# Gated products split between VectorE and GpSimd, and a maximum taken across partitions over PE

**Profiler page.** How to read it: one execution, slowest core, us unless ns; L and a number is a source line. 1 busy time by engine, 2 the same in 40 slices (tenths; PEclk the granted TensorE clock), 3 DMA queues, 4 the chain that set the end, 5 groups by cost and what they waited for, 6 DMA issues and landing times. The chain is left out here.

```text
span 1183.6 us, 29498 instructions
## 1 busy us (share of the span) xinstructions
PE 1046.9 (88%) x8239; PEld 718.2 (61%) x8239; DVE 948.6 (80%) x2999; ACT 767.3 (65%) x1930; POOL 359.4 (30%) x1154
## 2 busy tenths in 40 slices
PE   5999999997799999500999999999999999899998
PEld 4667777775444444200787555555555555799997
DVE  2998889887377699898535799999899997777774
ACT  2787878786434399896332688787877778444442
POOL 1135555553000000000001444444454553433430
PEclk9999999999799999855999999999999999899999
DMA  5111111110000046582000100000000000000000
GB/s 213 42 55 41 54 40 53 40 40 1 1 0 0 1 155 210 186 249 89 32 1 0 44 1 0 0 0 2 2 1 0 0 0 2 11 27 23 27 27 32
DMA packets 23724, 50.22 MB, mean 42 GB/s; under 512 B 3536, under 2 KB 8688, under 8 KB 23664
## 3 DMA queue, kind: packets, MB, share of 16 engines
q1 hardware_dynamic: 23520, 48.72, 12.7%
q10 hardware_dynamic: 144, 0.79, 0.2%
HBM read 32.72 MB, written 16.78 MB: 42 GB/s over the span
## 5 line engine op out<-in xcount | busy, mean ns | idle before, releaser
L1903 PE MATMUL down_out<-ffn_down,x_all 128*128 128x256 f32 x312 | 71.3, 390 | 72.4 <-ACT x_all L1887 72.1
L1903 PEld LDWEIGHTS down_out<-ffn_down,x_all 128*128 128x128 f32 x312 | 59.5, 195 | 84.3 <-ACT x_all L1887 73.8
L1167 PE MATMUL layer_pj<-ffn_gate,layer_xT 128*128 128x384 f32 x256 | 99.7, 512 | 1.4 <-ACT layer_xT L1243 1.4
L343 PE MATMUL patch_hy<-patch_w_patch,patch_patches 128*128 128x256 f32 x384 | 91.5, 390 | 6.9 <-DMA patch_patches<-in_patches 6.9
L1554 PE MATMUL wide_prod<-x_all,ffn_gate 128*128 (+1 forms) x192 | 86.8, 610 | 0.7 <-ACT x_all L1587 0.7
L343 PEld LDWEIGHTS patch_hy<-patch_w_patch,patch_patches 128*128 128x128 f32 x384 | 72.9, 197 | 16.1 <-DMA patch_w_patch<-in_w_patch 6.9
L1554 PE MATMUL wide_prod<-x_all,ffn_up 128*128 (+1 forms) x192 | 82.6, 592 | 0.0
L1249 ACT ACTIVATE layer_probs<-layer_sc 128x512 f32<-128x512 f32 x128 | 69.5, 595 | 1.9 <-PE layer_sc L1189 0.4
L1343 POOL TENSOR_TENSOR layer_sumsq<-layer_sumsq,layer_half_eps 128x20 f32<-128x20 f32 x64 | 18.3, 286 | 159.9 <-ACT layer_guess L1286 159.9
L1593 ACT COPY gate<-wide_prod 128x512 f32 (+1 forms) x48 | 28.1, 586 | 57.4 <-PE wide_prod L1554 57.4
L1554 PEld LDWEIGHTS wide_prod<-x_all,ffn_up 128*128 128x128 f32 x192 | 36.5, 190 | 45.9 <-issue 44.5
(11 more groups left out here) (278 smaller groups left out, 3004.9 us busy)
## 6 DMA issues: line engine op xcount, KB each, us to landing
patch_patches<-in_patches SPq DMA_DIRECT2D x32, 384.0 KB, 3.1
up_rows_dram<-wide_magic_x SPq DMA_DIRECT2D x48, 256.0 KB, 2.0
x_all<-up_rows_dram SPq DMA_DIRECT2D x24, 512.0 KB, 4.5
out<-experts_result SPq DMA_DIRECT2D x32, 128.0 KB, 1.7
patch_w_patch<-in_w_patch ACTq DMA_DIRECT2D x1, 768.0 KB, 5.9
patch_ffn_raw<-in_ffn_gate SPq DMA_DIRECT2D x1, 768.0 KB, 6.9
patch_ffn_raw<-in_ffn_up SPq DMA_DIRECT2D x1, 768.0 KB, 8.3
patch_ffn_raw<-in_ffn_down SPq DMA_DIRECT2D x1, 768.0 KB, 9.6
```

The source lines that it names most:

```text
L343: mm = pe.matmul(hy[:, 0:D], patches[:, s, c], w_patch[:, c], start=c == 0, stop=c == PC - 1)
L1167: mm = pe.matmul(pj[:, 0:QKV], xT[:, s, c], w_qkv[late][:, c], start=c == 0, stop=c == KC - 1)
L1903: mm = pe.matmul(out[:, s, 0:D], whole[:, s, c], w_down[:, c], start=c == 0, stop=c == FC - 1)
```

**Starting point.**

| what | value |
|---|---|
| time, median of 3 (lowest to highest) | 1187.41 us (1185.7 to 1188.51) |
| the profiled execution: time, span | 1185.38 us, 1183.6 us |
| busy share of the span: PE, VectorE, ScalarE, GpSimd | 88%, 80%, 65%, 30% |
| 501 to 557 us (mix stage): PE, VectorE, ScalarE, GpSimd busy | 0, 54.63, 48.47, 0 us |
| the same stretch: share of the DMA engines, data moved | 0.55, 169 GB/s |
| 560 to 632 us (down stage): PE, VectorE, ScalarE busy | 69.65, 31.86, 25.46 us |
| join in the mix and down stages: VectorE's wait for GpSimd | 0.48 and 0.49 us |
| an earlier stage's join over PE: PE's first matmul starts, VectorE reads the spread value | 311.95, 313.01 us |
| VectorE rounds one tile of 768 values a partition (line 1930) | 614 ns |
| SyncE's fetch of 512 KB of up rows, issue to landing, median | 4.5 us |

**Reference program.**

```python
def act_qdq(x):
    qmax = 2.0 ** (ACT_BITS - 1) - 1.0
    scale = jnp.maximum(jnp.max(jnp.abs(x)) / qmax, 1e-12)
    return jnp.clip(jnp.round(x / scale), -qmax - 1.0, qmax) * scale
...
up = act_qdq(x @ lpbq_dequant(w_up).T)
gate = act_qdq(x @ lpbq_dequant(w_gate).T)
sig = fixed_qdq_u16(jax.nn.sigmoid(gate))
gate = act_qdq(gate * sig)
o = act_qdq(gate * up)
return o @ lpbq_dequant(w_down).T
```

**Modification.** In the mix stage the chunks 3, 4 and 5 of each unit are rounded by ScalarE to 32-bit integers in place and multiplied in place by GpSimd; VectorE still takes the maximum of them, reading integers. Chunks 0, 1 and 2 stay with int16 and VectorE, and the gate rows of chunk 1 are rounded by VectorE instead of ScalarE (4 of the 48 roundings). Chunks are taken in the order 0, 3, 1, 4, 2, 5, and SyncE's fetches wait in the same order. The loops are written out. In the down stage the maximum is joined by a transpose on PE, a reduction on VectorE and a matmul with ones in place of GpSimd's all-reduce, and each rounding is two instructions, one for the f32 half and one for the integer half. Declarations are left out of the diff.

```diff
...
         up_rows = keep["up_back"]
         up_int = sb("up_int", [P, 3, UNIT], I16)
         gate_int = sb("gate_int", [P, 3, UNIT], I16)
+        gate_whole, up_whole = gate[:].bitcast(I32), up_rows.bitcast(I32)
         top = sb("top", [P, 8])
         scale_steps, up_ready = sem("scale_steps"), sem("up_ready")
-        gate_ready, mixed = sem("gate_ready"), sem("mixed")
+        gate_ready, own_gate_ready, mixed = sem("gate_ready"), sem("own_gate_ready"), sem("mixed")
+        whole_ready, pool_mixed = sem("whole_ready"), sem("pool_mixed")
         loaded = keep["up_loaded"]
+        ORDER = (0, 3, 1, 4, 2, 5)
+        OWN = 1
         block = ctx.enter_context(nc.Block())
 
         @block.sync
         def _(sp):
             for u in range(1, UNITS):
-                for oc in range(FC):
-                    sp.wait_ge(up_ready, FC * (u - 1) + oc + 1)
+                for oc in ORDER:
+                    if oc < HALF:
+                        sp.wait_ge(up_ready, HALF * (u - 1) + oc + 1)
+                    else:
+                        sp.wait_ge(pool_mixed, HALF * (u - 1) + oc - HALF + 1)
                     sp.dma_start(up_rows[:, oc], keep["up_dram"][:, oc, u * UNIT:(u + 1) * UNIT]).then_inc(loaded[oc], 16)
 
         @block.gpsimd
         def _(pool):
             pool.wait_ge(scale_steps, 2)
             nc.gpsimd.partition_all_reduce(top[:, 2:4], top[:, 0:2], P, MAX_ALL).then_inc(scale_steps, 1)
+            for u in range(UNITS):
+                for oc in range(HALF, FC):
+                    piece = gate_whole[:, oc, u * UNIT:(u + 1) * UNIT]
+                    pool.wait_ge(whole_ready, 2 * (HALF * u + oc - HALF + 1))
+                    nc.gpsimd.tensor_tensor(piece, piece, up_whole[:, oc], ALU.mult).then_inc(pool_mixed, 1)
 
         @block.scalar
         def _(act):
             act.wait_ge(scale_steps, 9)
 
-            def step(u, i, s, has, late):
-                for oc in range(FC):
-                    wait_for(act, loaded[oc], 16 * (u + 1))
-
-                    wait_for(act, mixed, FC * u + oc - 2)
-                    nc.scalar.activation(up_int[:, oc % 3], up_rows[:, oc], ACT.Copy, scale=sc[:, 5:6]).then_inc(up_ready, 1)
-                    nc.scalar.activation(gate_int[:, oc % 3], gate[:, oc, bass.ds(u * UNIT, UNIT)], ACT.Copy,
-                                         scale=sc[:, 4:5]).then_inc(gate_ready, 1)
-
-            over(act, step, (UNITS,), 0, 2)
+            def convert(u, oc):
+                own = gate[:, oc, u * UNIT:(u + 1) * UNIT]
+                act.wait_ge(loaded[oc], 16 * (u + 1))
+                if oc < HALF:
+                    wait_for(act, mixed, HALF * (u - 1) + oc + 1)
+                    nc.scalar.activation(up_int[:, oc], up_rows[:, oc], ACT.Copy, scale=sc[:, 5:6]).then_inc(up_ready, 1)
+                    if oc != OWN:
+                        nc.scalar.activation(gate_int[:, oc], own, ACT.Copy, scale=sc[:, 4:5]).then_inc(gate_ready, 1)
+                else:
+                    nc.scalar.activation(up_whole[:, oc], up_rows[:, oc], ACT.Copy, scale=sc[:, 5:6]).then_inc(whole_ready, 1)
+                    nc.scalar.activation(gate_whole[:, oc, u * UNIT:(u + 1) * UNIT], own, ACT.Copy, scale=sc[:, 4:5]).then_inc(whole_ready, 1)
+
+            for u in range(UNITS):
+                for oc in ORDER:
+                    convert(u, oc)
 
         @block.vector
         def _(dve):
...
             nc.vector.tensor_tensor(sc[:, 5:6], top[:, 0:1], sc[:, 0:1], ALU.mult).then_inc(scale_steps, 1)
             dve.wait_ge(scale_steps, 9)
 
+            def own_gate(u):
+                wait_for(dve, mixed, HALF * (u - 1) + OWN + 1)
+                nc.vector.tensor_scalar(gate_int[:, OWN], gate[:, OWN, u * UNIT:(u + 1) * UNIT], sc[:, 4:5], None,
+                                        ALU.mult).then_inc(own_gate_ready, 1)
+
             def product(u, oc):
-                wait_for(dve, up_ready, FC * u + oc + 1)
-                wait_for(dve, gate_ready, FC * u + oc + 1)
-                nc.vector.tensor_tensor(gate[:, oc, bass.ds(u * UNIT, UNIT)], gate_int[:, oc % 3], up_int[:, oc % 3],
-                                        ALU.mult).then_inc(mixed, 1)
+                dve.wait_ge(up_ready, HALF * u + oc + 1)
+                if oc == OWN:
+                    dve.wait_ge(own_gate_ready, u + 1)
+                else:
+                    dve.wait_ge(gate_ready, (HALF - 1) * u + (1 if oc < OWN else 2))
+                nc.vector.tensor_tensor(gate[:, oc, u * UNIT:(u + 1) * UNIT], gate_int[:, oc], up_int[:, oc], ALU.mult).then_inc(mixed, 1)
 
             def peak(u, oc):
-                wait_for(dve, mixed, FC * u + oc + 1)
-                nc.vector.tensor_reduce(keep["out_peaks"][:, oc, bass.ds(u, 1)], gate[:, oc, bass.ds(u * UNIT, UNIT)],
+                if oc < HALF:
+                    dve.wait_ge(mixed, HALF * u + oc + 1)
+                else:
+                    dve.wait_ge(pool_mixed, HALF * u + oc - HALF + 1)
+                nc.vector.tensor_reduce(keep["out_peaks"][:, oc, u:u + 1],
+                                        (gate if oc < HALF else gate_whole)[:, oc, u * UNIT:(u + 1) * UNIT],
                                         AX.X, ALU.max, apply_absolute_value=True)
 
-            def step(u, i, s, has, late):
-                for oc in range(FC):
-                    if has(0):
-                        product(u, oc)
-
-                    if oc and has(0):
-                        peak(u, oc - 1)
-                    if not oc and has(1):
-                        peak(u - 1, FC - 1)
-
-            over(dve, step, (UNITS,), 1, 2)
+            for u in range(UNITS):
+                own_gate(u)
+                product(u, 0)
+                if u:
+                    peak(u - 1, 4)
+                    peak(u - 1, 5)
+                product(u, 1)
+                peak(u, 0)
+                product(u, 2)
+                peak(u, 1)
+                peak(u, 3)
+                peak(u, 2)
+            peak(UNITS - 1, 4)
+            peak(UNITS - 1, 5)
 
 
 LATE_TILES = 6
+HALF = FC // 2
 
 
 def down_phase(nc, keep, ahead, constants):
...
 
         @block.gpsimd
         def _(pool):
-            pool.wait_ge(scale_steps, 1)
-            nc.gpsimd.partition_all_reduce(top[:, 1:2], top[:, 0:1], P, MAX_ALL).then_inc(scale_steps, 1)
             nc.gpsimd.memset(constants["rms_eps"][:], RMS_EPS)
             nc.gpsimd.memset(constants["half_eps"][:], RMS_EPS / 2)
             nc.gpsimd.memset(constants["three_halves"][:], 1.5)
...
 
         @block.tensor
         def _(pe):
+            pe.wait_ge(scale_steps, 1)
+            pe.transpose(kv[0:1, 0:P], top[:, 0:1], identity[:, :]).then_inc(top_turned, 1)
+            pe.wait_ge(row_ready, 2)
+            pe.matmul(kv[:, P:P + 1], row[0:1, 0:P], row[0:1, P:P + 1], start=True, stop=True).then_inc(top_spread, 1)
+
             def step(n, i, s, has, late):
                 wait_for(pe, whole_ready, n + 1)
                 wait_for(pe, added, n - 1)
...
         def _(dve):
 
             nc.vector.tensor_reduce(top[:, 0:1], keep["out_peaks"][:], AX.XY, ALU.max).then_inc(scale_steps, 1)
+            nc.vector.memset(row[0:1, 0:P], 1.0).then_inc(row_ready, 1)
+            dve.wait_ge(top_turned, 1)
+            nc.vector.tensor_reduce(row[0:1, P:P + 1], kv[0:1, 0:P], AX.X, ALU.max).then_inc(row_ready, 1)
+            dve.wait_ge(top_spread, 1)
+            nc.vector.tensor_copy(top[:, 1:2], kv[:, P:P + 1]).then_inc(scale_steps, 1)
             dve.wait_ge(scale_steps, 2)
             nc.vector.tensor_scalar(top[:, 2:3], top[:, 1:2], sc[:, 6:7], sc[:, 7:8], ALU.mult, ALU.mult).then_inc(scale_steps, 1)
             dve.wait_ge(scale_steps, 3)
...
 
             def round_out(n, s):
                 wait_for(dve, whole_ready, n - 1)
-                nc.vector.tensor_scalar(magic[:, s], gate[:, :, bass.ds(n * TILE, TILE)], sc[:, 9:10], MAGIC,
-                                        ALU.mult, ALU.add).then_inc(rounded, 1)
+                for k, of in enumerate((gate, gate_whole)):
+                    part = slice(k * HALF, (k + 1) * HALF)
+                    ins = nc.vector.tensor_scalar(magic[:, s, part], of[:, part, bass.ds(n * TILE, TILE)], sc[:, 9:10], MAGIC,
+                                                  ALU.mult, ALU.add)
+                ins.then_inc(rounded, 1)
 
             def add(n, s):
                 wait_for(dve, down_done, n + 1)
...
                     prepare(t)
                 if isinstance(t, int) and FIRST_LATE <= t < PEEL:
                     k = t - FIRST_LATE
-                    nc.vector.tensor_scalar(late_whole[:, k], gate[:, :, (NOW + k) * TILE:(NOW + k + 1) * TILE], sc[:, 9:10], MAGIC,
-                                            ALU.mult, ALU.add).then_inc(late_rounded, 1)
+                    for j, of in enumerate((gate, gate_whole)):
+                        part = slice(j * HALF, (j + 1) * HALF)
```

(7 more changed lines are left out.)

**Predicted.** The prediction took VectorE to bound the mix stage, with ScalarE close behind and the limit after the change. Its terms, -7.0 + 0.5 + 0.8 + 0.2 = -5.5 us, gave 1181.9 us, range 1179 to 1187 us.

**Effect.** Run time went up by 0.64%.

The kernel with the change took 1195.14 us (median of four runs; 1193.88 to 1195.76), the kernel before 1187.86 us beside it: a ratio of 1.0064, 95% interval 1.0051 to 1.0078. It is 7.3 us slower.

The account below looks back on a forecast made before the run.

Parts of the forecast that it names:

- half microsecond set aside for fetches: Mix stage: fetches queued behind GpSimd's first product may cost ScalarE 1 us; entered in the sum as +0.5 us.
- The stage ends near 549.5 instead of 556.5: 7 us less.: Mix stage: VectorE falls from 54.2 to 43.9 us, ScalarE becomes the limit at 45.9 us; the stage ends 7 us earlier.
- Contention: Mix stage: GpSimd and VectorE contending for SBUF could take back part of the gain; no size, left to the range.
- Splitting the first rounding costs 0.2 us; later ones hide behind PE.: Down stage: two instructions per rounding add 0.2 us once; PE sets the pace and hides the later ones.
- The join over PE: Between mix and down stages: joining the maximum takes about 1.1 us against 0.49, plus a copy, so 0.8 us more.
- GpSimd's speed and its start: Mix stage: a GpSimd product of 1024 costs at most 2.7 us; the first starts near 506.6, some 3.5 us after its data.
- The 9.0 us taken for the gap behind an all-reduce: GpSimd's first ordinary instruction stood 9.0 us behind an all-reduce; used to place its first mix-stage product near 506.6 us.
- The named way to end slower: Mix stage: if a 1024-wide integer product on GpSimd took 6 us, twelve would run to 578.6; time about 1211 us.

**Why the prediction was wrong.**

The forecast was 1181.9 us and faster; the kernel took 1195.14 us and was slower. The main cause is VectorE in two places. In the mix stage VectorE's products stand still while GpSimd runs: the stage, forecast to shrink by 7 us, took 58.89 us after 57.89, and 51.02 us with GpSimd multiplying only 64 of each 1024 columns. In the down stage each rounding, cut into two halves of three chunks, costs twice as much: the kernel before took 1195.3 us with that split alone. The sum of the forecast was -5.5 us; the three stages came to +8.8 us. Of these 14.3 us the mix stage is 7.5 (the half microsecond set aside for fetches included), the down stage 6.5 and the join 0.3.

With both causes removed (GpSimd multiplying only 64 of each 1024 columns, and the halves walked in another order) the kernel took 1181.67 us. That this lies near 1181.9 is chance and no support for the forecast: 15 of 16 columns of GpSimd's products are left out of that kernel, and its down stage still took 1.6 us more than the kernel before.

- **"The stage ends near 549.5 instead of 556.5: 7 us less."** This step failed. The count of work and the order of pieces were right: with GpSimd cut down to 64 columns the mix stage took 51.02 us instead of 57.89, 6.9 us less, with ScalarE setting the pace. With the full products it took 58.89. The forecast priced VectorE's remaining products at their old 1.13 us from start to start, as if GpSimd ran beside them for nothing; they took 2022 ns on average and up to 3407. Contention was named as something "which the range allows for", with no price; the upper end of the range left 5.1 us for it, and the stage lost 7.9. The Trainium skill, "SBUF — State Buffer", section "Who interferes with whom", says that a VectorE instruction with two SBUF inputs contends with a GpSimd instruction that reads SBUF, that the one issued first blocks the other fully, and that `tensor_reduce` never contends on trn2. The trace of the mix stage agrees: stretched products end 1.09 us behind GpSimd's instruction, GpSimd's own product behind one of VectorE's took 2.95 us instead of 2.38, and reductions take 1206 ns with or without GpSimd beside them. The second point does not hold everywhere: rows of the kernel before, shown below, differ, and there the measurement decides. The loss came to 9.7 us of VectorE's time (24.3 us for twelve products instead of 14.6), more than the 7 us to be won. When GpSimd's products were cut into quarters, VectorE's twelve took 17.7 us and the stage 53.94: the loss goes by the length of the instruction met, not by the bytes moved.
- **"Splitting the first rounding costs 0.2 us; later ones hide behind PE."** This failed too, by nearly as much: the down stage grew by 6.7 us. There were two errors. A half was taken to cost about half; it took 605 ns against 614 for the whole. And VectorE's load per tile was compared with PE's pace, when the roundings lie in a chain: VectorE takes its instructions in the order of the program, and there the rounding of a tile stands behind the sum of the tile two before; then ScalarE and PE follow. (The buffer that the rounding writes is free earlier, as soon as ScalarE has read it; no run moved the rounding ahead of the sum.) That chain had little slack. With 0.5 us more in it PE waits, and two tiles take 5.73 us instead of 5.22, or 4.1 us over the 16 tiles that run in a loop (16 x 0.51 / 2). The first rounding costs 0.5 us. The rest, 2.1 us, falls to the first ten tiles, which are written out one by one; there the roundings for later were split as well and stand in the same order.
- **Why a half costs as much as the whole.** The kernel with the halves walked as two groups of 64 tokens, in source and destination, took 415 ns a half and 1188.31 us in all. So the shape of the walk makes the difference, with length, number of instructions and type left as they were. The Trainium skill, "Advanced Engine Details and Errata", section "Mode Summary", says that an instruction from SBUF to SBUF with one tensor input takes two values a cycle only if the outermost dimensions of source and destination are both even, or both odd and equal. Source chunks lie apart, so the source walks three rows; in the destination they touch, and can be one run of 384. The measured times agree: six rows fast, three slow, two groups fast again. That the instruction sees the destination as one run is inferred from this and was not shown.
- **The join over PE, +0.8 us.** The direction was right and the size a little low: 1.79 us against 0.67, so 1.1 us more.
- **GpSimd's speed and its start.** The speed was right: the bound of 2.7 us for a product stood against 2.66 measured, waits for VectorE included. The start was forecast too late: 506.6 us, 7.7 us after the start of the stage, against 505.40, 5.4 us after it. The 9.0 us taken for the gap behind an all-reduce was misread as that before the first ordinary instruction; in that row nine memsets had run in between, directly behind the all-reduce. In the mix stage the gap was 6.75 us. Neither VectorE nor ScalarE waited for GpSimd in the stage, so this cost nothing. The half microsecond set aside for fetches did not appear; ScalarE waited 0.5 us in the stage, for a product of VectorE. The named way to end slower, a product of GpSimd of 6 us, is not what happened.

The kernel before had no work for GpSimd in its mix stage, so the rows chosen for the forecast could not show the contention. An earlier stage of it, the patch embedding, does show it (start us, length us, instruction):

```profile
82.44 0.19 POOL L192 TENSOR_TENSOR patch_pool_spare<-patch_magic 128x1 f32<-128x1 f32 x1
...
88.42 0.49 DVE L600 TENSOR_TENSOR patch_qk<-patch_by_cos,patch_by_sin 128x320 f32<-128x320 f32 x1
88.43 0.53 POOL L185 TENSOR_TENSOR patch_pool_spare<-patch_magic 128x1 f32<-128x1 f32 x1
```

Lines 192 and 185 are the same addition of one value a partition. By itself it took 193 ns. All 24 times that it started just behind VectorE's sum with two SBUF inputs it took 497 to 537 ns and ended 0.05 or 0.06 us behind that sum. A term for the contention could have been put in the forecast from there. The other direction is not as simple:

```profile
699.75 0.69 POOL L1325 TENSOR_TENSOR layer_rstd<-layer_small,layer_half_neg 128x2 f32<-128x2 f32 x1
699.92 0.49 DVE L1399 TENSOR_TENSOR layer_qk<-layer_turned 128x320 f32<-128x320 f32 x1
```

Here VectorE's sum of two SBUF inputs started inside a GpSimd instruction that raises two values a partition to a power, and in all 27 such places of the kernel before it still took 491 to 497 ns, as elsewhere, and ended before GpSimd did. So not every GpSimd instruction holds VectorE off until its end. The 1024-column products of the mix stage did; what sets the two apart was not tested.

**What to carry to other kernels.**

Before moving elementwise work from VectorE to GpSimd, list VectorE's instructions that will run at the same time. Beside long products on GpSimd the ones with two SBUF inputs lost up to the length of each GpSimd instruction they met, a rounding with one input lost time too, and reductions lost nothing. The profile prints that loss as busy time, so look for instructions that grew longer. When a copy or rounding by VectorE is split, check the outermost counts of source and destination: three rows against one run cost as much for half the values, two groups on both sides did not. Compare a longer instruction with the slack of the chain it lies in, the order of the engine's own program included, and not with the load of the engine that sets the pace.

**What the runs showed of the hardware.**

- GpSimd's 32-bit integer product of 1024 columns took 2379 ns at the least, and one of 256 columns 720 ns: four pieces cost 2.9 us where one costs 2.4, and still the changed kernel with its products cut into such pieces took 1191.0 us instead of 1195.14, since VectorE got in between.
- The exclusion goes both ways and is not only for products. In the kernel with 256-column pieces these took 972 ns on average and up to 1720, though their median was 731; and VectorE's rounding of 1024 values to int16, with one input, grew from 740 to 1146 ns.
- VectorE took the absolute maximum of 1024 values at 1206 ns from int32 as from f32, and in the walk of two groups it rounded 384 values at 414 ns from int32 and 416 from f32: reading integers cost nothing.
- Behind an all-reduce, GpSimd's next two-input instruction stood 6.75 us without work in the mix stage of the changed kernel, and 9.0 us in the down stage of the kernel before, where nine memsets ran in between without a wait. In the down stage of the changed kernel, which has no all-reduce, the same instruction followed its memsets at once (559.15 us, behind the memset of 559.10).
